# Instruction orders written out by hand for four engines in a fused graph kernel, up to the first layer

## The chip, the cores and the metric

The kernel runs on the 8 cores of one Trainium2 chip. Each core takes one of the 8 graphs of the batch and does all of its work alone; no core waits for another. The metric is the time of one execution in device microseconds, taken on the slowest of the 8 cores.

## The reference

```python
h = jnp.maximum(_layernorm(x, axis=-1), 0.0)
x = x + _L0_gnn_ref(h, adj, L0_gnn_U, L0_gnn_w_scale)
h = jnp.maximum(_layernorm(x, axis=-1), 0.0)
x = x + _L1_gnn_ref(h, adj, L1_gnn_W, L1_gnn_b, L1_gnn_gamma, L1_gnn_beta)

# _L0_gnn_ref, one step; W is adj, 2048 x 2048 for each graph
Ws = 0.5 * (W + jnp.swapaxes(W, -1, -2))
A = jax.nn.sigmoid(U @ U.T)                 # U is 2048 x 16, shared by all graphs
K = Ws * A[None, :, :]
deg = jnp.maximum(K.sum(axis=-1), EPS)
d = jax.lax.rsqrt(deg)
K = K * d[:, :, None] * d[:, None, :]
return w_scale * jnp.einsum('bnm,bmc->bnc', K, x)

# _L1_gnn_ref, three layers
hw = jnp.einsum('bnd,de->bne', h, W[l])
y = jnp.einsum('bji,bjd->bid', adj, hw) + b[l] + h
h = relu(layernorm(y) * gamma[l] + beta[l])
```

x is 2048 nodes by 64 channels in fp32, adj is 2048 by 2048 in fp32. All products stay in fp32 except the gate product U @ U.T, which is made of bf16 parts.

## The kernel before

A core has two stages. In the first it makes the gated symmetric matrix K and multiplies it with the normed x. In the second it runs three layers that multiply adj with h.

**Tiles.** The 2048 nodes are 16 tiles of 128. Because K is symmetric, only the upper triangle is computed from data: the host sends each row m of tiles (columns from tile m on) twice, once from adj (into `adjacency`, `Wt` in the code) and once from its transpose (into `k_upper`, `Kt`). A row is cut into chunks of 512 columns; the 40 pairs of row and chunk in the upper triangle are the **units** (0 to 3 are row 0, 4 to 7 row 1, and so on; 30 and 31 are row 9, 35 is the last of row 11, 36 is row 12, 39 is row 15). SyncE's queue loads the rows in order, with no wait ahead of them.

**What happens to a unit u.**
- a(u), the sum: `k_upper += adjacency`, on VectorE (line 604), or on GpSimd (line 556) for the 11 units in `AIDED`. It waits for the unit's transfer.
- g(u), the gate: TensorE multiplies the two bf16 factors into one of three PSUM banks (line 351). It waits for m(u-3), which frees the bank.
- s(u): ScalarE takes the sigmoid in that bank (line 487).
- m(u): VectorE multiplies `k_upper` with it and sums its columns into `row_sums` (line 614).

**The lower triangle** comes from 36 **turns**. A turn f is one or four 128x128 transposes on TensorE (line 362) into one of three banks, and then e(f), one or two copies on ScalarE into `adjacency`, with row sums (line 494). A turn waits for the m of its unit and for a free bank.

**Degrees.** When all columns of row n are there, VectorE sums them (sum_degree, line 623) and multiplies with the variance of x (bound_degree, line 628); GpSimd takes the power -1/2 (scale_root, line 560); VectorE scales the normed x of tile n with it (times_degree, line 638), which gives `degree_h` of tile n. After rows 7 and 15 GpSimd also takes eight powers at once (line 565).

**Contractions.** contract(s, p) multiplies tile s of `degree_h` with columns of half p of K (chunks 2p and 2p+1), on TensorE, in PSUM `acc`. It reads the part under the diagonal from `adjacency` (line 378) and the rest from `k_upper` (line 381), and waits for times_degree(s). There are 16 for each half. When those of half 0 are complete, ScalarE copies the result out (product_out, line 502) and TensorE turns it back in four transposes: leave(0), line 397.

**The first layer's norm.** leave(0) gives the first eight tiles of the new x. VectorE adds them to x (line 674), subtracts the mean (677), ScalarE squares (530), VectorE sums (683, 684), GpSimd takes the power (577), and VectorE scales (689), in two quarters of four tiles. Layer 0 may start with its first four steps when the first quarter is through, and the next four need the second.

**Layers.** A layer_step multiplies one tile of h with 1024 columns of adj (line 417), 4 matmul instructions. The lower rows of adj overwrite the turned tiles in `adjacency`; SyncE loads lower row m of half p when contract(m, p) is done, half 0 first. leave(1) comes behind the first two steps of layer 0.

**What sets the order.** Each engine runs its own list, and a list is made by a loop over the units with fixed distances. On TensorE g(u+2) comes first, then turns and contractions in turn; the contractions of row s stand 4 units behind the row's last unit (`LAG`), those of half 1 for s from 7 on (`LATER`) at the very end, and leave(0) behind the second of these. The lists of ScalarE, VectorE and GpSimd have similar loops (`TURNS_AT`, a(v+2) ahead of m(v), bound_degree at v-2, sum_degree at v-1, times_degree at v-3). Semaphores carry all waits, so the order in a list decides only what an engine does next and what stands behind a wait.

## Time and profile before

| | |
|---|---|
| time, median of 3 runs | 184.36 us (183.2 to 185.5) |
| the profiled execution's own time | 183.33 us |
| its span on the slowest core | 181.8 us (cores 180.9 to 181.8) |
| TensorE busy | 153.6 us, 85% of the span |
| VectorE, ScalarE, GpSimd busy | 101.0, 58.1, 45.5 us |
| moved by DMA | 27.46 MB |

The span runs from the first to the last instruction of the core. The profiled execution took 1.5 us more than that span, and lies 1.03 us under the median. Times within the trace are microseconds from the span's start. A fp32 matmul of the program is two matmul instructions in the trace.

### The profile page before, as it was taken

To read this page: it belongs to the slowest core of one execution; us is meant where nothing else is said; L and a number is where in the kernel's file an instruction comes from. 1 tells how busy PE (TensorE), PEld (TensorE's weight loads), DVE (VectorE), ACT (ScalarE), POOL (GpSimd) and SP (SyncE) were. 2 spreads that over 40 slices of the span, in tenths; PEclk is the share of its full clock that TensorE was granted. 3 is DMA by queue.
4 is the path that set the end of the run, shared out by engine and by line. 5 is a ranking of instruction groups with operands and counts; after the bars stand their busy time and mean duration, and the time that the engine had idled before them with its cause. 6 is when DMAs were issued, how large, how long until landed. Compare 5 with 4: busy or idle time off the path is not lost.

```text
span 181.8 us, 3103 instructions; the slowest of 8 cores (180.9 to 181.8 us)
## 1 busy us (share of the span) xinstructions
PE 153.6 (85%) x848; PEld 71.3 (39%) x848; DVE 101.0 (56%) x385; ACT 58.1 (32%) x193; POOL 45.5 (25%) x47
## 2 busy tenths in 40 slices
PE   0382298897979999999999999999999999999910
PEld 0250064353535533464333432433343435366610
DVE  3667595878878996273620245551045366017682
ACT  0665277778967894111100111100110110011000
POOL 2036213444533616230400030040004012002401
PEclk9999999999999999999999999999999999999985
DMA  4999999999999946999960000000000000000020
GB/s 69 244 314 333 341 338 345 322 329 304 321 306 309 252 41 213 356 322 351 243 256 6 0 0 0 4 0 0 0 0 0 4 2 0 0 4 0 0 87 29
DMA packets 12064, 27.46 MB, mean 151 GB/s; under 512 B 1808, under 2 KB 5136, under 8 KB 12048
## 3 DMA queue, kind: packets, MB, share of 16 engines
q1 hardware_dynamic: 12048, 27.27, 48.5%
q8 instruction: 7, 0.11, 0.3%
q14 instruction: 9, 0.07, 0.2%
HBM read 26.74 MB, written 0.52 MB: 150 GB/s over the span
## 4 chain that ended last, share of the span: by engine, by line
PE 60%; SPq 21%; DMA 9%; issue 3%; DVE 3%; ACT 1%; POOLq 1%; DVEq 0%; ACTq 0%
PE acc L417 42%; SPq L307 12%; DMA k_upper<-upper 9%; SPq L305 8%; PE acc L378 6%; PE gates L417 4%; PE turned L399 4%; PE acc L381 2%; PE turned L362 1%; DVE k_upper L614 1%; ACT adjacency L494 1%; PE turned L397 1%; POOLq L127 1%; DVE gates L657 0%; PE gates L351 0%
## 5 line engine op out<-in xcount | busy, mean ns | idle before, releaser
L417 PE MATMUL acc<-adjacency,k_upper 128*64 128x512 f32 (+1 forms) x384 | 77.2, 558 | 0.0
L417 PEld LDWEIGHTS acc<-adjacency,k_upper 128*64 128x64 f32 x384 | 27.8, 137 | 45.0 <-issue 42.7
L582 POOL TENSOR_TENSOR rstd<-variance,minus_half 128x8 f32<-128x8 f32 (+1 forms) x7 | 12.1, 1731 | 75.4 <-DVE variance L650 71.2
L710 DVE SCALAR_TENSOR_TENSOR k_upper<-turned,k_upper 128x64 f32<-128x64 f32 x48 | 7.5, 220 | 35.6 <-PE turned L399 35.5
L614 DVE SCALAR_TENSOR_TENSOR k_upper<-k_upper,gates 128x512 f32<-128x512 f32 (+3 forms) x40 | 23.8, 602 | 4.9 <-ACT gates L487 2.9
L494 ACT ACTIVATE adjacency<-turned 128x256 f32<-128x256 f32 (+1 forms) x64 | 23.1, 375 | 7.2 <-PE turned L362 5.0
L351 PE MATMUL gates<-u_right,u_left 128*128 128x512 bf16 (+3 forms) x40 | 14.8, 392 | 11.5 <-DVE k_upper L614 11.1
L487 ACT ACTIVATE gates<-gates 128x512 f32<-128x512 f32 (+3 forms) x40 | 20.6, 535 | 8.5 <-PE gates L351 8.5
L502 ACT ACTIVATE product_out<-acc 128x512 f32<-128x512 f32 (+1 forms) x8 | 4.5, 568 | 56.3 <-PE acc L417 50.1
L604 DVE TENSOR_TENSOR k_upper<-k_upper,adjacency 128x512 f32<-128x512 f32 (+3 forms) x29 | 18.2, 626 | 6.3 <-DMA k_upper<-upper 6.3
L381 PE MATMUL acc<-k_upper,degree_h 128*64 128x512 f32 (+3 forms) x80 | 21.4, 538 | 0.0
L556 POOL TENSOR_TENSOR k_upper<-k_upper,adjacency 128x512 f32<-128x512 f32 x11 | 16.2, 1472 | 18.9 <-DMA k_upper<-upper 18.9
L378 PE MATMUL acc<-adjacency,degree_h 128*64 128x512 f32 (+3 forms) x72 | 19.6, 535 | 0.7 <-DVE degree_h L638 0.6
L362 PE MATMUL turned<-ident,k_upper 128*128 128x128 f32 x120 | 19.3, 292 | 0.0
L362 PEld LDWEIGHTS turned<-ident,k_upper 128*128 128x128 f32 x120 | 14.3, 148 | 9.5 <-issue 8.7
L560 POOL TENSOR_TENSOR node_scale<-degree_times_variance,minus_half 128x1 f32<-128x1 f32 x16 | 8.8, 551 | 24.4 <-DVE degree_times_variance L628 21.1
L494 ACT ACTIVATION_READ_ACCUMULATOR adjacency<-turned 128x1 f32 x64 | 13.4, 209 | 0.0
L351 PEld LDWEIGHTS gates<-u_right,u_left 128*128 128x128 bf16 x40 | 3.9, 101 | 19.5 <-issue 19.4
L507 ACT ACTIVATE gates<-k_upper 128x512 f32<-128x512 f32 (+1 forms) x6 | 3.4, 566 | 25.4 <-DVE k_upper L719 25.4
L730 DVE TENSOR_TENSOR k_upper<-k_upper,rstd 128x512 f32<-128x512 f32 (+1 forms) x7 | 4.3, 617 | 9.0 <-POOL rstd L582 9.0
L381 PEld LDWEIGHTS acc<-k_upper,degree_h 128*64 128x64 f32 x80 | 7.2, 136 | 4.4 <-issue 3.2
L451 PE MATMUL turned<-ident_bf,adjacency 128*128 128x128 bf16 x16 | 2.0, 307 | 7.7 <-DVE adjacency L768 6.7
(65 smaller groups left out, 120.1 us busy)
## 6 DMA issues: line engine op xcount, KB each, us to landing
adjacency<-upper SPq DMA_DIRECT2D x10, 512.0 KB, 12.8
k_upper<-upper SPq DMA_DIRECT2D x10, 512.0 KB, 14.6
adjacency<-lower SPq DMA_DIRECT2D x8, 512.0 KB, 12.7
adjacency<-upper SPq DMA_DIRECT2D x2, 448.0 KB, 12.4
k_upper<-upper SPq DMA_DIRECT2D x2, 448.0 KB, 14.3
adjacency<-lower SPq DMA_DIRECT2D x2, 448.0 KB, 11.1
adjacency<-upper SPq DMA_DIRECT2D x2, 384.0 KB, 14.4
k_upper<-upper SPq DMA_DIRECT2D x2, 384.0 KB, 15.5
```

What stands on the lines that cost most here:

```text
L305: sp.dma_start(Wt[:, m, lo:hi], rows_of(upper, src, w)).then_inc(w_in[m][q], 16)
L307: sp.dma_start(Kt[:, at + lo:at + hi], rows_of(upper, src + P * w, w)).then_inc(w_in[m][q], 16)
L351: nc.tensor.matmul(gates[:, u % GATES, 0:unit_cols(m, c)], ul[:, m * P:(m + 1) * P], ur[:, n0:n0 + unit_cols(m, c)], start=True, stop=True ...
L362: t = nc.tensor.transpose(turned[:, f % TURNED, at:at + P], Kt[:, tile_at(m, n):tile_at(m, n) + P], ident[:, :])
L378: m = nc.tensor.matmul(acc[o:o + C, p, 0:lower], lhs, Wt[:, s, c * CH:c * CH + lower], start=False, stop=(s == T - 1), skip_group_check=True)
L381: m = nc.tensor.matmul(acc[o:o + C, p, lower:CH], lhs, Kt[:, unit_at(s, c):unit_at(s, c) + CH - lower], start=(s == 0), stop=(s == T - 1), ...
L417: m = nc.tensor.matmul(acc_of(n)[a * C:(a + 1) * C, :], h[l][:, j * C:(j + 1) * C], Wt[:, j, c * CH + k0 * P:c * CH + k1 * P], start=(j == ...
L487: nc.scalar.activation(gates[:, u % GATES, 0:n], gates[:, u % GATES, 0:n], ACT.Sigmoid).then_inc(gated, 1)
L494: copy = nc.scalar.activation(Wt[:, n, first * P:(first + k) * P], turned[:, f % TURNED, at:at + k * P], ACT.Copy, accum_out=rows[:, n, NC ...
L556: nc.gpsimd.tensor_tensor(Kt[:, at:at + n], Kt[:, at:at + n], Wt[:, m, lo:lo + n], ALU.add).then_inc(aid_summed, 1)
L604: nc.vector.tensor_tensor(Kt[:, at:at + n], Kt[:, at:at + n], Wt[:, m, lo:lo + n], ALU.add).then_inc(summed, 1)
L614: nc.vector.scalar_tensor_tensor(out=Kt[:, at:at + n], in0=Kt[:, at:at + n], scalar=1.0, in1=gates[:, u % GATES, 0:n], op0=ALU.mult, op1=A ...
```

## The change

The loops that placed gates, turns, contractions, sums and degree steps are replaced by four strings, one for each engine. A letter is one step, and the how-manieth of its kind is counted along the string: on TensorE `g` is a gate, `t` a turn, `0` and `1` the next contraction of half 0 or 1, `l` is leave(0). On VectorE `a` and `m` are the sum and the product of a unit, `s`, `b`, `t` the three degree steps, `v` the variance of x. On ScalarE `s` is a sigmoid, `e` a turn's copy, `q` the squares of x, `u` the second part of the left factor. On GpSimd `a` is a sum and `r` a root. The steps themselves, their waits and their number are the same, save that ScalarE's wait for the variance of x moves from turn 0 to turn 19, the first whose copy lands where the squares of x lie.

```diff
-    LAG = 4
-    LATER = 7
-    CONTRACT_AT = [[] for _ in range(NU + LAG)]
-    for s in range(T):
-        CONTRACT_AT[LAST[s] + LAG].append((s, (0, 1) if s < LATER else (0,)))
-    CONTRACT_AT[-1] += [(s, (1,)) for s in range(LATER, T)]
+    TENSOR_ORDER = ("ggggtgggtgtgttgtttgg110g0ggtg10ttgtgtg1g0ttggtt1g0ttgggtt01gggt10gttgtttgg01gt1g"
+                    "ttg0ggt0gt1t0tt0gt00001l11111")
...
-            for u in range(AHEAD):
-                gate(u)
-            turn_factor(0, 1)
-            pe.wait_ge(ident_made, 2)
-            for u in range(NU + LAG):
-                if u + AHEAD < NU:
-                    gate(u + AHEAD)
-
-                turns = list(range(turns_before(u), turns_before(u + 1))) if u < NU else []
-                shares = [(s, p) for s, halves in CONTRACT_AT[u] for p in halves]
-                for i in range(max(len(turns), len(shares))):
-                    if i < len(shares):
-                        contract(*shares[i])
-                        if shares[i] == (LATER + 1, 1):
-                            leave(0)
-                    if i < len(turns):
-                        turn(turns[i])
+            for kind, i in in_order(TENSOR_ORDER):
+                if (kind, i) == ("g", 2):
+                    turn_factor(0, 1)
+                    pe.wait_ge(ident_made, 2)
+                if kind == "g":
+                    gate(i)
+                elif kind == "t":
+                    turn(i)
+                elif kind == "l":
+                    leave(0)
+                else:
+                    contract(i, int(kind))
...
+                if f == OVER_SCRATCH:
+
+                    act.wait_ge(x_var_made, 1)
```

**TensorE, the end of the first stage.** Line 378/381 (382/385 after) are contractions, two matmuls where a half's chunks are read whole and more where the diagonal cuts them; 362 (366) are turns, 351 (355) gates, 397 (401) is leave(0). Before, from the gate of unit 38 on:

```order
L351 MATMUL gates<-u_right,u_left 128x256
L362 MATMUL turned<-ident,k_upper 128x128 x8
L351 MATMUL gates<-u_right,u_left 128x128
L378 MATMUL acc<-adjacency,degree_h 64x512 x2
L362 MATMUL turned<-ident,k_upper 128x128 x5
L378 MATMUL acc<-adjacency,degree_h 64x512 x2
L362 MATMUL turned<-ident,k_upper 128x128
L378 MATMUL acc<-adjacency,degree_h 64x512 x8
L381 MATMUL acc<-k_upper,degree_h 64x512 x4
L397 MATMUL turned<-ident,product_out 128x2x64 x4
```

and after:

```order
L355 MATMUL gates<-u_right,u_left 128x256
L366 MATMUL turned<-ident,k_upper 128x128 x4
L382 MATMUL acc<-adjacency,degree_h 64x128
L385 MATMUL acc<-k_upper,degree_h 64x384
L385 MATMUL acc<-k_upper,degree_h 64x512
L366 MATMUL turned<-ident,k_upper 128x128 x4
L382 MATMUL acc<-adjacency,degree_h 64x512 x2
L366 MATMUL turned<-ident,k_upper 128x128 x5
L382 MATMUL acc<-adjacency,degree_h 64x512 x2
L355 MATMUL gates<-u_right,u_left 128x128
L366 MATMUL turned<-ident,k_upper 128x128
L382 MATMUL acc<-adjacency,degree_h 64x512 x8
```

The contraction of tile 9 for half 1 now stands between turns 31 and 32; those of tiles 7 and 8 stand further up. Behind the last four contractions of half 0 there is one of half 1 (tile 10), then leave(0), then five (tiles 11 to 15); before, there were two, leave(0), and seven.

**VectorE, around row 9's sum** (384 columns, unit 30). Lines 604 (608 after) are sums, 614 (618) products, 623, 628, 638 (627, 632, 642) the degree steps. Before:

```order
L614 SCALAR_TENSOR_TENSOR k_upper,row_sums<-k_upper,gates 128x512 x2
L638 TENSOR_SCALAR degree_h<-degree_h,node_scale 128x64
L604 TENSOR_TENSOR k_upper<-k_upper,adjacency 128x384
L614 SCALAR_TENSOR_TENSOR k_upper,row_sums<-k_upper,gates 128x512
L623 TENSOR_REDUCE twice_degree<-row_sums 128x1
L604 TENSOR_TENSOR k_upper<-k_upper,adjacency 128x512
L628 SCALAR_TENSOR_TENSOR degree_times_variance<-twice_degree,x_variance 128x1
L632 TENSOR_SCALAR degree<-twice_degree 128x8
L614 SCALAR_TENSOR_TENSOR k_upper,row_sums<-k_upper,gates 128x512
```

and after:

```order
L618 SCALAR_TENSOR_TENSOR k_upper,row_sums<-k_upper,gates 128x512
L632 SCALAR_TENSOR_TENSOR degree_times_variance<-twice_degree,x_variance 128x1
L636 TENSOR_SCALAR degree<-twice_degree 128x8
L618 SCALAR_TENSOR_TENSOR k_upper,row_sums<-k_upper,gates 128x512
L627 TENSOR_REDUCE twice_degree<-row_sums 128x1
L642 TENSOR_SCALAR degree_h<-degree_h,node_scale 128x64
L632 SCALAR_TENSOR_TENSOR degree_times_variance<-twice_degree,x_variance 128x1
L608 TENSOR_TENSOR k_upper<-k_upper,adjacency 128x384
L618 SCALAR_TENSOR_TENSOR k_upper,row_sums<-k_upper,gates 128x384
```

The products of units 28 and 29, the degree steps of rows 7 and 8 up to bound_degree(8), and times_degree(7) moved from behind row 9's sum to ahead of it.

## Rows read from the trace of the kernel before

**Rows 1.** The page's head: busy time and the span in 40 slices.

```profile
PE 153.6 (85%) x848; PEld 71.3 (39%) x848; DVE 101.0 (56%) x385; ACT 58.1 (32%) x193; POOL 45.5 (25%) x47
...
PE   0382298897979999999999999999999999999910
...
PEclk9999999999999999999999999999999999999985
```

**Rows 2.** The chain that ended last, in order of time: start, us, what.

```profile
40.08 16.22 DMA k_upper<-upper
...
70.42 3.58 PE acc L378 x16
74.00 1.72 PE acc L381 x8
75.72 0.59 PE turned L397 x4
...
82.54 1.72 PE acc L417 x8
84.25 0.59 PE turned L397 x4
84.84 17.32 PE acc L417 x80
```

**Rows 3.** Busy time of each engine in stretches of the span.

```profile
25.00:56.40 31.40, 27.31 (x160) 14.51 (x159) 25.03 (x76) 25.29 (x103) 13.47 (x13) 1.00 1.00 321
56.40:70.40 14.00, 13.37 (x78) 6.28 (x74) 13.30 (x57) 11.64 (x52) 5.68 (x8) 1.00 0.70 167
82.50:172.90 90.40, 90.35 (x497) 37.76 (x493) 36.10 (x158) 8.05 (x15) 13.06 (x8) 1.00 0.13 41
```

**Rows 4.** Who waited for whom from 25 to 56.4 us: total, times, longest.

```profile
PE gates L351 <- DVE k_upper L614: 3.5, 4, 1.0
PE acc L378 <- DVE degree_h L638: 0.6, 2, 0.4
DVE k_upper L604 <- DMA k_upper<-upper: 3.3, 4, 1.0
DVE k_upper L614 <- ACT gates L487: 2.9, 4, 1.2
```

**Rows 5.** VectorE in order of time, around row 9's arrival.

```profile
54.81 0.85 DVE L638 TENSOR_SCALAR degree_h<-degree_h,node_scale 128x64 f32<-128x64 f32 x1
56.39 0.56 DVE L604 TENSOR_TENSOR k_upper<-k_upper,adjacency 128x384 f32<-128x384 f32 x1 [0.73 <-DMA k_upper<-upper]
56.87 0.68 DVE L614 SCALAR_TENSOR_TENSOR k_upper<-k_upper,gates 128x512 f32<-128x512 f32 x1
...
59.70 0.25 DVE L638 TENSOR_SCALAR degree_h<-degree_h,node_scale 128x64 f32<-128x64 f32 x1
```

**Rows 6.** The same for GpSimd.

```profile
54.34 1.27 POOL L556 TENSOR_TENSOR k_upper<-k_upper,adjacency 128x512 f32<-128x512 f32 x1
58.45 0.55 POOL L560 TENSOR_TENSOR node_scale<-degree_times_variance,minus_half 128x1 f32<-128x1 f32 x1 [2.83 <-DVE degree L632]
58.96 1.86 POOL L565 TENSOR_TENSOR degree_rsqrt<-degree,minus_half 128x8 f32<-128x8 f32 x1
```

**Rows 7.** The norm behind leave(0), on ScalarE and VectorE.

```profile
74.11 0.60 ACT L502 ACTIVATE product_out<-acc 128x512 f32<-128x512 f32 x1 [3.23 <-PE acc L378]
76.43 0.28 DVE L674 SCALAR_TENSOR_TENSOR x_residual<-turned,degree_out,x_residual 128x64 f32<-128x64 f32 x1 [2.37 <-PE turned L397]
81.11 0.43 DVE L689 SCALAR_TENSOR_TENSOR k_upper<-k_upper,rstd 128x256 f32<-128x256 f32 x1 [0.59 <-POOL rstd L577]
82.07 0.43 DVE L689 SCALAR_TENSOR_TENSOR k_upper<-k_upper,rstd 128x256 f32<-128x256 f32 x1 [0.54 <-POOL rstd L577]
```

**Rows 8.** Stretches in which the lower rows of adj arrive.

```profile
69.50:85.00 15.50, 15.50 (x87) 7.42 (x85) 6.79 (x39) 2.76 (x9) 5.25 (x6) 1.00 0.99 331
85.00:94.00 9.00, 9.00 (x44) 3.02 (x42) 5.06 (x25) 0.78 (x2) 1.99 (x2) 1.00 0.95 292
94.00:100.00 6.00, 6.00 (x31) 2.01 (x28) 0.00 (x0) 0.00 (x0) 0.00 (x0) 1.00 0.06 22
```

More of the change, by code:

```diff
@@ L93, in adjacency_mixer @@
                 TURN_NEEDS.append((UNITS.index((m + 1, c)), [(n, m, 2), (n + 1, m, 2)]))
-    TURNS_AT = [[] for _ in range(NU + 1)]
-    waiting = sorted(TURN_NEEDS, key=lambda turn: (turn[0], turn[1][0][0]))
-    for u in range(NU + 1):
-        for k in range(2):
-            if waiting and waiting[0][0] < u and (k == 0 or len(waiting) > 3 or LAST[waiting[0][1][0][0]] < u + 2):
-                TURNS_AT[u].append(waiting.pop(0)[1])
-    TURNS = [turn for at in TURNS_AT for turn in at]
-    def turns_before(u):
-        return sum(len(at) for at in TURNS_AT[:u])
+    TURNS = [turn for _, turn in sorted(TURN_NEEDS, key=lambda turn: (turn[0], turn[1][0][0]))]
+    OVER_SCRATCH = min(f for f, turn in enumerate(TURNS) for to, first, k in turn if to >= T - 4 and first + k > TC)
     def turns_needed(n):
@@ L115, in aided_before, with in_order @@
         return sum(v < u for v in AIDED)
-    LAG = 4
-    LATER = 7
-    CONTRACT_AT = [[] for _ in range(NU + LAG)]
-    for s in range(T):
-        CONTRACT_AT[LAST[s] + LAG].append((s, (0, 1) if s < LATER else (0,)))
-    CONTRACT_AT[-1] += [(s, (1,)) for s in range(LATER, T)]
+    TENSOR_ORDER = ("ggggtgggtgtgttgtttgg110g0ggtg10ttgtgtg1g0ttggtt1g0ttgggtt01gggt10gttgtttgg01gt1g"
+                    "ttg0ggt0gt1t0tt0gt00001l11111")
+    VECTOR_ORDER = ("mmammammvamamsbsbamttamammsbamtamammsbatmaammsbmtaammsbmatmmsbamtammsambmstbamta"
+                    "masbamtamsmabmastambamsatbsmbtsbtmstbt")
+    SCALAR_ORDER = ("ssssessqseseeesussesesseesseseessseeeessseesseesseessseeesseseesseesseseseeese")
+    GPSIMD_ORDER = ("aaaarrarararararaarrrrrrrrr")
+    def in_order(order):
+        seen = dict.fromkeys(order, 0)
+        for kind in order:
+            yield kind, seen[kind]
+            seen[kind] += 1
     ctx = ExitStack()
@@ L565, in degree_roots @@
                 nc.gpsimd.tensor_tensor(dis[:, mine], deg_half[:, mine], expo[:, mine], ALU.pow).then_inc(dis_made, 1)
-            for u in range(NU + 3):
-                if u in AIDED:
-                    add_transposed(u)
-                for n in range(T):
-                    if LAST[n] == u - 3:
-                        scale_root(n)
-                        if n % HT == HT - 1:
-                            degree_roots(n // HT)
+            for kind, i in in_order(GPSIMD_ORDER):
+                if kind == "a":
+                    add_transposed(AIDED[i])
+                else:
+                    scale_root(i)
+                    if i % HT == HT - 1:
+                        degree_roots(i // HT)
             for q in range(QUARTERS):
@@ L782, in _ @@
             right_side(1)
-            for u in range(2):
-                add_transposed(u)
-            for v in range(NU + 4):
-                if v + 2 < NU:
-                    add_transposed(v + 2)
-                for n in range(T):
-                    if LAST[n] == v - 2:
-                        bound_degree(n)
-                if v < NU:
-                    times_gate(v)
-                if v == 1:
-                    x_variance()
-                for n in range(T):
-                    if LAST[n] == v - 1:
-                        sum_degree(n)
-                    if LAST[n] == v - 3:
-                        times_degree(n)
+            own = [u for u in range(NU) if u not in AIDED]
+            for kind, i in in_order(VECTOR_ORDER):
+                if kind == "a":
+                    add_transposed(own[i])
+                elif kind == "m":
+                    times_gate(i)
+                elif kind == "s":
+                    sum_degree(i)
+                elif kind == "b":
+                    bound_degree(i)
+                elif kind == "t":
+                    times_degree(i)
+                else:
+                    x_variance()
             dve.wait_ge(const_in, 16 * 6)
```

31 lines of the change are left out of this document (15 added, 16 removed).

## The prediction

> **What bounds the kernel now.** I read the head of the page first. TensorE is the busiest engine, and from the seventh of the 40 slices on it is nearly always full; the granted clock stands at its upper digit until the last two slices [rows 1]. The chain of waits then says what that means for the end: from 70.42 us on the chain runs on TensorE without a break, through the last contractions, leave(0), and the three layers [rows 2]. The stretch table confirms it: from 82.5 to 172.9 us TensorE is busy for 90.35 of 90.40 us [rows 3]. Nothing in the layers waits, and the change touches no instruction in them. So whatever the change does is read off one moment, the start of layer 0, which is 82.54 us now [rows 2]. A microsecond there is a microsecond at the end.
>
> What sets 82.54? Work back. Ahead of it stand seven contractions, 76.31 to 82.54, or 6.23 us, 0.89 us each. Ahead of them leave(0), 0.59 us; then two contractions, 1.72 us, and the last four of half 0, which end at 74.00 [rows 2]. I call that end **X**. Layer 0 starts at X + 8.54 now. Before X, the stretch from 25 us (the first contractions are possible about then) holds 27.31 us of TensorE's work up to 56.4 and 13.37 us up to 70.4, where the last four start [rows 3]. That is 40.68 us of work in 45.4 us: **4.72 us idle**, 4.09 of it ahead of 56.4. Those idle times have a name: 3.5 us are gates that wait for VectorE to free a bank, 0.6 us contractions that wait for degree_h [rows 4]. VectorE in turn waited 3.3 us for transfers and 2.9 us for sigmoids in that stretch [rows 4]. From 56.4 to 70.4 VectorE is as full as TensorE, 13.30 of 14.00 us [rows 3].
>
> **The change, part by part.**
>
> *1. Fewer contractions behind half 0.* Three contractions of half 1 (tiles 7, 8, 9) go from the tail to places ahead of X, and leave(0) stands behind one contraction instead of two. Behind X there are now 0.89 us (tile 10), 0.59 us (leave), and five contractions, 4.45 us, in all 5.93 us. But another chain runs beside: the norm. leave(0) ended at 76.31, and the first quarter's scaling ended at 81.11 + 0.43 = 81.54 [rows 2, 7], 5.23 us later. Before, seven contractions (6.23 us) covered that by 1.0 us. Five cover 4.45 us, so TensorE will wait 0.78 us, and the cover is gone: the norm now ends last. Layer 0 starts at X + 0.89 + 0.59 + 5.23, with some 0.06 us for the signal, X + 6.77. Against X + 8.54 that is a **gain of 1.77 us**. Is product_out ready for leave(0)? It began 0.11 us behind X and took 0.60 [rows 7]; the one contraction takes 0.89, so it is, with 0.2 us to spare. The second quarter ends 0.96 us behind the first [rows 7] and is wanted only after four steps, 3.46 us by 17.32 / 80 x 16 [rows 2]: covered.
>
> *2. What the three contractions cost ahead of X.* They are 3 x 0.89 = 2.67 us of work that TensorE has to find room for between 25 us and X. With every idle microsecond as before, X would move out by 2.67 and parts 1 and 2 would lose 0.9 us together. If they all fall into idle time, they cost nothing.
>
> *3. The new interleaving.* It can only pay by taking TensorE's idle time away, or by pulling work ahead of 25 us. Write I for the idle time left between 25 us and the last four contractions, less the work pulled ahead of 25 us. The start of layer 0 then moves by 2.67 - 1.77 + (I - 4.72) = **I - 3.82 us**. This is the whole sum; I is its one unknown. No row shows I, so I bound it. From above: the same idle, I = 4.72, a loss of 0.90. From below: no idle, and in the stretch ahead of 25 us some turns of row 1 brought forward. The products of units 4 and 5 there wait behind x_variance and sum 6 now, and no longer will; three turns of about 0.45 us and their gates are 1.5 us at most. That is I = -1.5, a gain of 5.3.
>
> Why I take a value low between them. The idle times of rows 4 come from the loop: the product that frees a bank stood behind a sum whose transfer hadn't landed. The plainest place is row 9. VectorE stood still for 0.73 us until 56.39, with the products of units 28 and 29 queued behind that sum [rows 5], though both gates could be had. In the new list two products (0.69 us each with the read of the sums), sum and bound of rows 7 and 8 and times_degree(7) stand ahead of it, about 1.9 us of VectorE's work. The time is there: VectorE was idle for 31.40 - 25.03 = 6.4 us from 25 to 56.4 [rows 3]. So behind 56.4 VectorE has some 11.4 us where it had 13.3, and TensorE's gates and turns, which hang on it, can be done by about 68.5. On TensorE itself the second contraction of row 6, turns 24 to 26 and the gates 31 and 32 can come ahead of 56.4 (0.89 + 0.45 + 0.45 + 0.11 + 0.4, and half of the contraction then running, together some 2.7 us); there it has only 4.09 us of idle time to put them in, and contractions that now come two gates earlier in each row want some of that as well. I can't expect it all to be used: each row's chain of sum_degree, bound_degree, root on GpSimd (0.55 us [rows 6]) and times_degree is an exposure of about a microsecond, and TensorE's contractions now stand closer behind it. I take 1.5 us idle and 1.0 us pulled ahead of 25 us, **I = 0.5: a gain of 3.3 us**. Then the last four contractions start at about 68.9, X is 72.5 and layer 0 starts at 79.2.
>
> *4. The other engines and the queue.* SyncE's upper loads wait for nothing and keep their times. Lower rows of half 0 wait for contractions that now end earlier, so they start no later; the first large one wanted behind the second quarter is row 9, 13 steps into layer 0, or 79.2 + 11.3 = 90.5. Transfers run full from 69.5 to 85 and are over by 94 [rows 8], half 0 first (92 of the 120 tiles of 64 KB), so these are there by about 88. Half 1 is wanted behind 20 steps, later than 96. Cost nothing. The moved wait for x_variance on ScalarE (turn 19 instead of 0) has one answer, nothing. The degree powers of rows 8 to 15 are done well ahead of leave(0).
>
> **One rule against the change.** A times_degree that takes 0.25 us at 59.70 took 0.85 us at 54.81 [rows 5, 6]: it ended at 55.66, and GpSimd's sum of 1.27 us, begun at 54.34, ended at 55.61. At 59.70 GpSimd was in its power of 1.86 us, and times_degree was not held up. So GpSimd's sums hold VectorE, its powers don't. In the new list GpSimd goes straight from each root into a sum for rows 2 to 5, and the times_degree of that row follows, so it may meet such a sum each time. The Trainium skill, "SBUF — State Buffer", section "SBUF: two separate sides", says that the two engines share a port pair as an exclusive lock for a whole instruction. The trace agrees for the sums, with 0.85 against 0.25 us, and not for the powers.
>
> **The rivals.**
>
> *A, forecast: most idle time is used*, I between -0.2 and 1.3, gain 2.5 to 4.0, 180.4 to 181.9 us. For it: the idle has named causes, and the order removes them.
>
> *B, the stages pack nearly without a gap*, I about -0.8, gain 4.6, 179.8 us. For it: before 56.4 both engines have room at once. Against: VectorE would have to be done by 67.5.
>
> *C, the waits change their place.* GpSimd's sums hold times_degree as in the rule above: four to five times 0.6 to 1.0 us, some 3.5 us, take VectorE's 6.4 idle us down to 2.9, of which transfers claim their part; contractions closer behind times_degree wait where gates waited. Half of the old idle is left, I = 2.4, gain 1.4, 183.0 us.
>
> *D, the change doesn't do what its strings say at the end*: the norm stretches beyond 5.23 us when it starts earlier, because the transfers of lower rows, the degree powers or the second leave meet it, and the gain of part 1 is lost. 3.3 - 1.8 = 1.5, 182.9 us. Nothing in rows 7 or 8 speaks for it.
>
> *E, slower.* The lists are strict: a contraction that waits for times_degree(n) has the next gates behind it, so ScalarE and VectorE starve, which delays the next row's degree. The place is the pair of contractions at rows 2 to 8 in front of gates 16 to 34. With a wait of 1 us in each of seven rows beside 0.7 us that is left of the old idle, I = 7.7 and the time is 3.9 us longer, 188.3 us. It decides from I = 3.8 on for a loss at all and from 7.5 on for one over 2%. Against it: now such waits are 0.6 us in all [rows 4].
>
> **How the numbers follow.** The sum is made against the profiled execution, 183.33 us, which gives 180.0; the median of the runs is 1.03 us higher, so the time for comparison is 184.36 - 3.3 = **181.1 us**. Chances: A 0.50, B 0.22, C 0.14, D 0.06, E 0.08 (of that 0.05 over 2%). A measurement of this kernel can tell about 2%, 3.7 us, from no change. Faster by more needs I under 0.1: all of B and some 0.17 of A, 0.39. Slower by over 2%: 0.05. Within: 0.56. The range leaves out E and the far side of B: from 179.4 (gain 5.0, I = -1.2) to 183.6 (gain 0.8, below C and D).
>
> **What would show each step.** Part 1: behind leave(0) five contractions in about 4.4 us, then a wait of 0.6 to 0.9 us of TensorE for the norm, and first quarter 5.2 us behind leave(0). Part 3: idle of TensorE from 25 us to the last four contractions near 1.5 us instead of 4.72; X near 72.5; VectorE through units 28 and 29 when row 9 lands at 56.3. Layer 0 at 79.2, and from there 90.4 us of full TensorE as before, with no transfer waited for. The prediction is wrong if new waits of TensorE for line 642 add up beyond 2 us, if the norm takes longer, or if the layers, of which I say that nothing changes, do.

## The result and the profile after

The changed kernel takes 186.83 us, the median of four runs (186.04 to 187.53), beside 184.71 us for the kernel before in the same comparison (183.2 to 185.5). The ratio is **1.0153, with a 95% interval from 1.011 to 1.0197**: slower by 1.5%, where 1.8% faster was forecast. It lies outside the range (179.4 to 183.6) and on its wrong side. Executions counted as disturbed are left out of every comparison here, so one run below has no ratio and a few ratios rest on few executions.

The head of the page after (the slowest core, span 185.5 us) answers to [rows 1]:

```profile
PE 155.0 (84%) x848; PEld 71.1 (38%) x848; DVE 107.5 (58%) x385; ACT 58.2 (31%) x193; POOL 44.0 (24%) x47
...
PE   0283768768979989998999999999999999999920
...
PEclk9998599999999999999999999999999999999995
```

The instructions are as many as before on each engine, and VectorE is busy for 6.5 us longer with them. TensorE reads 7 6 8 7 6 8 in slices 5 to 10, where [rows 1] has 2 9 8 8 9 7, and its unbroken nines begin with slice 20 instead of 13; slice 19 holds the wait for the norm. The chain of waits after answers to [rows 2]: start, us, what.

```profile
75.53 3.85 PE acc L382 x17
...
80.04 0.64 PE turned L401 x4
...
85.47 0.43 DVE k_upper L693
...
86.04 1.94 PE acc L421 x8
```

Layer 0 starts at 86.04 us, 3.50 later than 82.54. leave(0) starts at 80.04, and the one contraction ahead of it takes 0.89, so X is 79.15 instead of the 72.5 that I named. The chain now passes through VectorE (L693) ahead of the layer: the norm ends last, as forecast. The stretches of after, which answer to [rows 3] (us, then busy time and count of TensorE, its weight loads, VectorE, ScalarE, GpSimd; granted clock; DMA share; GB/s):

```profile
25.00:56.40 31.40, 24.93 (x140) 12.51 (x140) 27.69 (x73) 22.72 (x88) 12.83 (x14) 1.00 0.99 320
...
25.00:75.40 50.40, 42.62 (x237) 20.84 (x235) 43.73 (x132) 35.90 (x144) 18.46 (x22) 1.00 0.94 291
86.00:176.50 90.50, 90.46 (x496) 37.93 (x496) 36.50 (x158) 7.47 (x14) 13.37 (x9) 1.00 0.07 22
```

The layers are as full as before, 90.46 of 90.50 us. All of the loss lies ahead of 75.4 us, where the last four contractions start 5.0 us later than before (70.4); the new end gives some 1.6 us of that back. TensorE is idle for 50.40 - 42.62 = 7.8 us from 25 us to the last four contractions, at full clock. Before, it was 4.72 and I had forecast 1.5. From 25 to 56.4 TensorE does 2.4 us less work than before while VectorE is busy for 2.7 us more.

The stretch ahead of 25 us belongs to the account, before (core 4) and after (core 7, the slowest of each):

```profile
10.00:25.00 15.00, 7.51 (x32) 3.90 (x30) 10.13 (x26) 7.92 (x17) 6.48 (x5) 1.00 0.99 333
```

```profile
10.00:25.00 15.00, 9.33 (x43) 5.43 (x41) 10.46 (x23) 9.06 (x24) 5.40 (x4) 0.77 0.99 325
```

TensorE does 1.8 us more there, so work was pulled ahead of 25 us, as forecast. From 10 us to the last four contractions it works 9.33 + 42.62 = 51.95 us instead of 7.51 + 40.68 = 48.19, and stands idle for 13.45 us instead of 12.21. The new lists thus moved idle time from ahead of 25 us to behind it and added 1.2 us, while the work grew by 3.8 us: 2.67 for the three contractions, and 1.1 that no row here divides further. The clock is not what lengthened it: core 4 of the same execution, at full clock throughout, works 52.03 us up to there.

**What VectorE does with its time.** Who made VectorE wait, first in the kernel before (10 to 82 us), then after (10 to 85): total us, times, longest.

```profile
DVE k_upper L604 <- DMA k_upper<-upper: 6.3, 7, 2.0
DVE k_upper L614 <- ACT gates L487: 2.9, 4, 1.2
DVE k_upper L614 <- POOL k_upper L556: 1.8, 1, 1.8
DVE degree_h L638 <- POOL node_scale L560: 0.6, 1, 0.6
DVE twice_degree L623 <- ACT adjacency L494: 0.5, 2, 0.3
```

```profile
DVE k_upper L618 <- POOL k_upper L563: 2.3, 2, 1.7
DVE degree_h L642 <- POOL node_scale L567: 2.0, 5, 0.7
DVE k_upper L618 <- DVE k_upper L608: 1.7, 10, 0.2
DVE twice_degree L627 <- DVE k_upper L618: 1.4, 8, 0.2
DVE k_upper L618 <- ACT gates L486: 1.3, 3, 1.0
...
DVE twice_degree L627 <- ACT adjacency L496: 1.2, 2, 1.0
...
DVE k_upper L608 <- DMA k_upper<-upper: 0.3, 1, 0.3
```

The transfer waits went, as forecast: 6.3 to 0.3. Two kinds that hardly stood in the list before are new: roots, and VectorE waiting **for itself**, 18 times. VectorE in order of time, where the old list stood still for row 9 [rows 5], and some stretches ahead of it:

```profile
36.15 0.69 DVE L608 TENSOR_TENSOR k_upper<-k_upper,adjacency 128x512 f32<-128x512 f32 x1
36.76 0.68 DVE L618 SCALAR_TENSOR_TENSOR k_upper<-k_upper,gates 128x512 f32<-128x512 f32 x1
...
39.80 1.18 DVE L642 TENSOR_SCALAR degree_h<-degree_h,node_scale 128x64 f32<-128x64 f32 x1 [0.51 <-POOL node_scale L567]
...
54.26 1.18 DVE L642 TENSOR_SCALAR degree_h<-degree_h,node_scale 128x64 f32<-128x64 f32 x1
55.35 1.80 DVE L608 TENSOR_TENSOR k_upper<-k_upper,adjacency 128x512 f32<-128x512 f32 x1
...
58.64 0.69 DVE L608 TENSOR_TENSOR k_upper<-k_upper,adjacency 128x512 f32<-128x512 f32 x1
59.51 0.69 DVE L618 SCALAR_TENSOR_TENSOR k_upper<-k_upper,gates 128x512 f32<-128x512 f32 x1 [0.17 <-DVE k_upper L608]
...
61.23 0.25 DVE L642 TENSOR_SCALAR degree_h<-degree_h,node_scale 128x64 f32<-128x64 f32 x1
61.50 0.56 DVE L608 TENSOR_TENSOR k_upper<-k_upper,adjacency 128x384 f32<-128x384 f32 x1
```

and GpSimd beside it:

```profile
38.80 0.90 POOL L567 TENSOR_TENSOR node_scale<-degree_times_variance,minus_half 128x1 f32<-128x1 f32 x1 [4.09 <-DVE degree_times_variance L632]
39.67 1.26 POOL L563 TENSOR_TENSOR k_upper<-k_upper,adjacency 128x512 f32<-128x512 f32 x1
...
54.12 2.49 POOL L563 TENSOR_TENSOR k_upper<-k_upper,adjacency 128x512 f32<-128x512 f32 x2
```

Three things are to be seen. The root ends, GpSimd goes into a sum at once (39.67), the times_degree that waited for the root starts 0.13 us later and ends when that sum does: 1.18 us instead of 0.25. With two sums in a row (54.12 to 56.61) it costs twice, and VectorE's own sum at 55.35 takes 1.80 us. Next, a product behind its *own* sum starts 0.87 us behind it (58.64 to 59.51), and one behind another unit's sum 0.61 us (36.15 to 36.76): a dependent neighbour of this kind costs 0.26 us, of which 0.17 shows as a wait. The new list has 30 dependent neighbours, 12 of them a sum with its product, and 18 show a wait; the old one has 5 and shows none. Last, row 9's sum comes at 61.50 with no transfer wait, where it came at 56.39. VectorE, not the transfer, is late.

An account from the rows, 10 us to layer 0. Freed: transfers 6.0, sigmoids 1.6, in all 7.6 us. Spent: times_degree takes 9.6 us in 16 instead of 6.0, so 3.6; dependent neighbours 3.1 as waits and 18 x 0.09 = 1.6 of lost overlap; roots 1.4; turns' copies 0.7; GpSimd's sums 0.5; VectorE's sums 18.6 instead of 18.2, so 0.4. That is 11.3, and 3.7 more than was freed, beside the 3.50 us of layer 0. Small groups are left out, so the closeness is partly luck, but the order of sizes is plain.

TensorE's side, 10 to 85 us:

```profile
PE gates L355 <- DVE k_upper L618: 5.0, 9, 1.8
PE acc L385 <- DVE degree_h L642: 4.8, 5, 1.7
PE turned L366 <- DVE k_upper L618: 2.5, 5, 1.0
PE acc L382 <- DVE degree_h L642: 0.6, 2, 0.3
```

and in the kernel before, from 10 us on:

```profile
PE gates L351 <- DVE k_upper L614: 11.1, 10, 2.6
```

Contractions wait 5.4 us for degree_h instead of 0.6 [rows 4], gates and turns 7.5 us for VectorE instead of 11.1. The waits have for the most part changed their place. Are those for degree_h cause or symptom? And is it the clock? Cores 0 and 1 of the same execution say no to the second: they were granted full clock from 10 to 40 us, and lose all the same (core 0, columns as above):

```profile
10.00:25.00 15.00, 10.65 (x51) 6.26 (x49) 11.94 (x27) 9.93 (x30) 5.63 (x5) 1.00 1.00 328
25.00:40.00 15.00, 11.20 (x62) 5.25 (x60) 12.91 (x33) 10.32 (x38) 6.22 (x7) 1.00 0.99 327
```

3.8 us are idle in the second 15, and layer 0 starts at 84.95. Core 4 had full clock from 10 to 80 us in both profiles, and its layer 0 starts at 85.06 instead of 82.31 by the same view. Over the eight cores it starts at 83.7 to 86.0, before at 81.4 to 82.3.

### The profile page after: what moved, and what is told of

Its sections match the earlier page's. It is cut to its first block, busy times and chain, and to the rows that moved or that the text cites. A ratio compares the mean times of both kernels' runs of the same rounds, so it can differ in the third digit from the quotient of the medians.

```text
span 185.5 us, 3103 instructions; the slowest of 8 cores (183.2 to 185.5 us)
## 1 busy us (share of the span) xinstructions
PE 155.0 (84%) x848; PEld 71.1 (38%) x848; DVE 107.5 (58%) x385; ACT 58.2 (31%) x193; POOL 44.0 (24%) x47
## 4 chain that ended last, share of the span: by engine, by line
PE 60%; DVE 12%; issue 9%; DMA 7%; ACT 4%; SPq 2%; POOL 2%; DVEq 1%; POOLq 1%; ACTq 0%
PE acc L421 41%; DMA k_upper<-upper 7%; PE acc L382 5%; PE gates L421 4%; PE turned L403 4%; DVE k_upper L618 4%; PE acc L385 3%; DVE k_upper L608 2%; PE turned L366 2%; ACT adjacency L496 2%; DVE degree_h L642 2%; ACT gates L486 1%; SPq L309 1%; DVE x_residual L678 1%; SPq L311 1%
## 5 line engine op out<-in xcount | busy, mean ns | idle before, releaser
L588 POOL TENSOR_TENSOR rstd<-variance,minus_half 128x8 f32<-128x8 f32 (+1 forms) x7 | 12.1, 1729 | 75.4 <-DVE variance L654 71.2
L608 DVE TENSOR_TENSOR k_upper<-k_upper,adjacency 128x512 f32<-128x512 f32 (+3 forms) x29 | 18.6, 646 | 0.3 <-DMA k_upper<-upper 0.3
L567 POOL TENSOR_TENSOR node_scale<-degree_times_variance,minus_half 128x1 f32<-128x1 f32 x16 | 9.5, 593 | 37.7 <-DVE degree_times_variance L632 33.2
L563 POOL TENSOR_TENSOR k_upper<-k_upper,adjacency 128x512 f32<-128x512 f32 x11 | 14.4, 1320 | 12.4 <-DMA k_upper<-upper 12.4
L642 DVE TENSOR_SCALAR degree_h<-degree_h,node_scale 128x64 f32<-128x64 f32 x16 | 9.6, 604 | 2.4 <-POOL node_scale L567 2.0
```

The lines of the kernel that those rows point to most:

```text
L563: nc.gpsimd.tensor_tensor(Kt[:, at:at + n], Kt[:, at:at + n], Wt[:, m, lo:lo + n], ALU.add).then_inc(aid_summed, 1)
L588: nc.gpsimd.tensor_tensor(kept(rstd[:, p, :], n), mine, expo[:, 0:mine.shape[1]], ALU.pow).then_inc(rstd_made, 1)
L608: nc.vector.tensor_tensor(Kt[:, at:at + n], Kt[:, at:at + n], Wt[:, m, lo:lo + n], ALU.add).then_inc(summed, 1)
L642: nc.vector.tensor_scalar(mine, mine, 0.0, scale[:, n:n + 1], ALU.max, ALU.mult).then_inc(dh_made, 1)
```

## The experiments

Theories: **port**, GpSimd's sums hold times_degree; **neighbours**, dependent pairs in VectorE's list; **strict TensorE list**, my rival E; **the end**, part 1 doesn't pay. All ratios are to the kernel before on the same chip.

First four runs. **The end alone** is part 1 on the kernel before. **The new VectorE list alone** is the kernel before with the new VECTOR_ORDER and ScalarE's wait at turn 19. **The old one put back** is the changed kernel with VectorE's old order (only the variance of x stands three products later than it did). **Pairs apart** is the changed kernel with 25 of the 30 neighbours parted by exchanging letters.

```diff
-    LATER = 7
+    LATER = 10
-                        if shares[i] == (LATER + 1, 1):
+                        if shares[i] == (LATER, 1):
```

> The kernel before with only part 1 of the change: contractions of half 1 go to the end from tile 10 on instead of 7, and leave(0) stands behind the first of them, with six in all behind half 0. By the sum of the prediction, the layers start 1.77 us sooner behind the end of half 0, and three contractions, 2.67 us, have to find room ahead of it, where from 56 us on TensorE has only 0.6 us idle: if none fits in, the time is 0.9 us longer (ratio 1.005); if all do, 1.8 us shorter (0.990). Behind the tail TensorE waits about 0.8 us for the norm in either case. I expect 1.000 to 1.005.

> The kernel before, with only VectorE's new list (and ScalarE's wait for the variance at turn 19, which that list needs). TensorE, ScalarE and GpSimd keep the old order. Theory V: VectorE loses as in the changed kernel, ratio to before 1.015 to 1.03, VectorE's waits for itself near 3 us. Theory T: near 1.00, since TensorE's list is the old one.

```diff
-    VECTOR_ORDER = ("mmammammvamamsbsbamttamammsbamtamammsbatmaammsbmtaammsbmatmmsbamtammsambmstbamta"
-                    "masbamtamsmabmastambamsatbsmbtsbtmstbt")
+    VECTOR_ORDER = ("mamammamvsabmamtamamsbmamtammsabmamtmamsabmmtamsabmmtamsabmmtamsabmmtamsabmamtsa"
+                    "bmamtsabmamtsabmamtsabmsbmtsbmtsbtsbtt")
```

> The changed kernel, with VectorE's list alone put back to the old loop's order (the variance of x stays behind the product of unit 4, which the other new lists need). Theory V: the loss sits in VectorE's new list, where dependent instructions stand next to each other (30 such pairs against 5 in the old order, some 0.17 us each) and where times_degree meets GpSimd's sums (about 1 us each, six rows). Then this kernel is faster than the changed one by 4 us or more and at or below the kernel before: ratio to before 0.98 to 1.00, first gate-to-degree stage over by 75 us, few 0.17 us waits of VectorE. Theory T: the loss sits in TensorE's new list (contractions that wait for degree_h, 5.4 us in the changed kernel, with gates queued behind them). Then it stays: ratio 1.01 to 1.02.

```diff
+    VECTOR_ORDER = ("mmamammmvaammssbbatmtaammmsabmtaammmsabtmaammsmbtaammsmbatmmsabmtammasmmbstbatam"
+                    "masabmtammsabmastambamsatbsmbtstmbstbt")
```

> The changed kernel, with VectorE's list changed only by swaps of neighbours, so that an instruction no longer stands right behind the one whose result it needs: 5 such pairs instead of 30. Everything else is the changed kernel's. If the latency between neighbours is the main loss, the 0.17 us waits go (some 4 us of VectorE's time), and the time falls by 2 to 4 us: ratio to before 0.995 to 1.005. If the meetings with GpSimd's sums are the main loss, times_degree stays at 1.2 us in rows 1 to 6 and the time falls by under 1.5 us: ratio 1.008 to 1.015.

The end alone: 1.0032 [0.999, 1.0075], as expected. Its layer 0 shows the norm as the last to come, with 0.90 us of wait, and leave(0) 6.02 us ahead of it, as after has 6.00:

```profile
79.18 0.65 PE L397 MATMUL turned<-ident,product_out 128*128 128x128 f32 x4
...
85.20 1.94 PE L417 MATMUL acc<-adjacency,k_upper 128*64 128x512 f32 x8 [0.90 <-DVE k_upper L689]
```

The VectorE list alone: 1.0392 [1.0334, 1.0449]. The old list put back: 1.111 [1.1022, 1.1198], far worse than either whole. Both lie outside everything that I had expected of them. In the second, who waits on TensorE and on VectorE, 10 to 110 us:

```profile
PE acc L385 <- DVE degree_h L642: 13.9, 5, 4.6
...
DVE k_upper L618 <- ACT gates L486: 27.5, 14, 4.6
```

A contraction early on TensorE whose times_degree is late on VectorE stops gates, and VectorE then waits for sigmoids. This is rival E's circle in full, in two lists that don't fit. So the lists are coupled, and exchanging one of them alone doesn't tell what it is worth in its own set. Pairs apart: 1.0124 [1.0055, 1.0194], not told from the change itself. The self-waits fell, but the exchanges brought times_degree closer behind its root, and the wait came back there: 7.3 us in 12 times for the root, 2.0 in 5 in the changed kernel. What the pairs cost by themselves is not shown by it.

**The port.** Four versions of the changed kernel. In the first, GpSimd waits ahead of each sum for times_degree of its latest root. In the second, this wait and the pairs apart go together. In the third, times_degree goes to ScalarE, as a Relu with a scale for each row, behind the root. The fourth has GpSimd's old order, in which the sums from unit 14 on stand one root earlier.

```diff
+            roots = 0
...
+                    if roots:
+                        pool.wait_ge(dh_made, roots)
...
+                    roots = i + 1
```

> The changed kernel with one added wait on GpSimd: a sum that stands behind the root of row n waits until VectorE's times_degree(n) is done. VectorE's, TensorE's and ScalarE's lists are untouched. Theory P (the meetings on the shared port are the main loss): times_degree falls from 1.18 us to 0.25 us in rows 1 to 6, VectorE gains some 5.5 us ahead of row 9, and the time falls by 3 us or more, to a ratio of 0.985 to 1.000 against the kernel before. Rival S (the root's latency and the strict lists are the main loss, or GpSimd's sum then holds VectorE's next sum instead): times_degree is short but the time falls by under 1 us, ratio above 1.008.

> The wait on GpSimd of the first of these runs together with the swapped neighbours of the earlier one (dependent pairs 5 instead of 30). Theory P with latency second: both gains add, ratio 0.975 to 0.992. If swapped neighbours only turn the 0.17 us waits into waits for the root (7.3 us of them in the earlier run), it lies within 0.5% of the run with the wait on GpSimd alone.

```diff
+                elif kind == "d":
+                    act.wait_ge(scale_made, i + 1)
+                    mine = dh[:, i * C:(i + 1) * C]
+                    nc.scalar.activation(mine, mine, ACT.Relu, scale=scale[:, i:i + 1]).then_inc(dh_made, 1)
```

> The changed kernel with times_degree moved from VectorE to ScalarE (one activation, relu of the scaled tile), placed in ScalarE's list two steps behind the last step that it can't do without. VectorE then neither waits for a root nor meets GpSimd's sum in times_degree. Theory P and the rival of root latency both expect a gain here, P of 5.5 us of VectorE's time, the rival of the 2.0 us of waits for roots; together the time falls by 4 us or more, to 0.975 to 0.995 against before. If only TensorE's strict list counts, it stays above 1.008.

```diff
-    GPSIMD_ORDER = ("aaaarrarararararaarrrrrrrrr")
+    GPSIMD_ORDER = ("aaaarraararararararrrrrrrrr")
```

> The changed kernel with GpSimd's list alone put back: each sum one place earlier against the roots (the sum of unit 14 ahead of the root of row 2, and so on). Theory P: a sum is then done before its root where its data is there, and the next one's transfer is often still out when times_degree comes, so fewer meetings (two to four instead of seven) and a time 1.5 to 3 us shorter than the changed kernel, ratio 1.000 to 1.008. If roots now come later by a sum of 1.27 us and contractions wait for them, the time is as long as the changed kernel's or longer: 1.015 and up.

> The changed kernel with GpSimd's old list, the same kernel as before under a new name, with more rounds, since two of its eight cores started layer 0 at 84.2 and 85.5 us and the other six at 81.1 to 82.1, where all cores of the changed kernel lie at 83.7 to 86.0. Theory P (sums that follow a root at once meet times_degree): with the sum ahead of the root the meetings go on most cores, and the time is 1.5 to 3 us shorter than the changed kernel's, ratio to before 0.998 to 1.008. If a late transfer in front of a root costs as much on the slowest core, the ratio is 1.008 to 1.015.

The wait: **1.0084** [1.0048, 1.012], where theory P expected 1.000 at most. The line of times_degree says that the meetings are gone, minimum, median and longest in ns:

```profile
L646 DVE TENSOR_SCALAR degree_h<-degree_h,node_scale x16: 245/253/255, 27.3 to 76.2; 128x64 f32<-128x64 f32 x16
```

and the waits (10 to 84 us) what came in their place: TensorE waits for degree_h 1.3 us instead of 5.4, but longer for gates, and VectorE's products wait 4.6 us for GpSimd's delayed sums instead of 2.3.

```profile
PE gates L355 <- DVE k_upper L622: 6.1, 9, 2.6
...
PE acc L385 <- DVE degree_h L646: 1.0, 1, 1.0
```

```profile
DVE k_upper L622 <- POOL k_upper L563: 4.6, 4, 1.6
```

Taking away 4 us of waits for degree_h gave some 1.3 us of time, so I read them as mostly a symptom of a late VectorE. GpSimd's old order gives 1.0043 [0.999, 1.0097] in its second run, but from three of twelve executions: all twelve lie at 183.0 to 190.2 us, with a median of 186.47 beside 183.96 for the kernel before, and in the profiled one the eight cores start layer 0 anywhere from 80.8 to 85.5 us. The first run, at 183.67 to 187.12, has no ratio. What this order gains in the changed kernel is therefore not shown. The wait and the pairs apart together: 1.0216 [1.0157, 1.0276], worse than the wait alone and against the expected sum of gains; root waits are 7.4 us in 12 there. On ScalarE: 1.0864 [1.0789, 1.094], since ScalarE now stands still for each root (21.8 us in 15 times, up to 3.3) and the sigmoids queue behind.

**A VectorE list with neighbours parted and roots given time**: one sum right ahead of its own product instead of 12, 17 dependent pairs in all. It ran with the new GpSimd order, with that order and the wait, and with the old GpSimd order. The wait on the kernel before is a control.

```diff
+    VECTOR_ORDER = ("mmammammvaammsbsbaamttammmsbaamtammmsbatmaammsbmtaammsbmatmmsbaamtmmasmbmstbaamt"
+                    "masbaamtmasmbmastambamsatbsmbtsbtmstbt")
```

> The same list of VectorE without the wait on GpSimd: times_degree and the sums still meet. If the meetings cost what the run with the wait showed (about 0.7% of the time), this is that much slower than the run before it in this call: 0.998 to 1.010.

> The changed kernel with GpSimd's sum waiting for times_degree of the row before, and VectorE's list with sums moved ahead of the place where they are needed: 1 sum stands right before its product instead of 12, and some of them fill the gap between bound_degree and times_degree, in which VectorE waited for the root. Against the run with that wait alone (ratio 1.008) it saves up to 1.7 us of neighbour waits and 2.0 us of root waits of VectorE: ratio 0.99 to 1.003 if VectorE is the bound ahead of row 9; no gain, 1.005 to 1.012, if the wait for GpSimd's later sums takes that back.

> That list of VectorE with GpSimd's old list. Best of both by theory P: few meetings, few neighbour waits. 0.985 to 1.000 if no core is caught behind a late transfer; 1.005 if one is.

> The kernel before, with GpSimd's sum behind a root waiting for times_degree of that row. In the kernel before three times_degree met a sum (0.85 to 1.02 us instead of 0.25), while VectorE had idle time ahead of row 9. If meetings cost only where VectorE is the bound, this changes little: 0.997 to 1.003. If the wait delays sums that products wait for, up to 1.01.

List alone 1.0052 [1.0021, 1.0082], with the wait 1.0052 [1.0026, 1.0079], with the old GpSimd order **1.0005** [0.9965, 1.0044]. The control is 0.998 [0.9943, 1.0017]. So VectorE's list by itself takes away two thirds of the loss (1.0153 to 1.0052), and the two intervals don't touch (each is taken beside the kernel before, on its own chip). With this list the meetings cost nothing that can be measured: with and without the wait the ratio is the same, though times_degree takes up to 1.27 us without it and 0.26 with it. The last step, to 1.0005, lies within the noise. The loss is gone with two strings changed, VectorE's and GpSimd's, and TensorE's is not among them.

**What is left.** Call the version at 1.0005 the mended one. Three contractions of the end are put back in it; the new GpSimd order goes alone onto the kernel before; the contractions of rows 2 to 7 move one place down the mended version's TensorE list. Then the mended version ran once more, on one chip beside the one with the end put back.

```diff
-    TENSOR_ORDER = ("ggggtgggtgtgttgtttgg110g0ggtg10ttgtgtg1g0ttggtt1g0ttgggtt01gggt10gttgtttgg01gt1g"
-                    "ttg0ggt0gt1t0tt0gt00001l11111")
+    TENSOR_ORDER = ("ggggtgggtgtgttgtttgg110g0ggtg10ttgtgtg1g0ttggtt1g0ttgggtt01gggt10gttgtttgg0gtgtt"
+                    "g0ggt0gtt0tt0gt000011l1111111")
```

> The best kernel so far (changed kernel, VectorE's list with sums ahead, GpSimd's old list, 1.0005) with part 1 undone on TensorE: contractions of tiles 7 to 9 for half 1 back in the tail, leave(0) behind the second of nine. The sum of the prediction says that part 1 gives 1.8 us when the three contractions fit into idle time and costs 0.9 when they don't. If they fit, this run is slower than the best one by about 1%: 1.005 to 1.010. If the end of half 0 comes earlier by what they took, it is level or faster: 0.995 to 1.002.

> The kernel before, with GpSimd's new list alone: roots of rows 2 to 6 ahead of the sum that stood ahead of them. By theory P, sums that follow a root at once meet times_degree only where it comes within 1.3 us behind the root; in the old list of VectorE it comes about 2 us behind bound_degree, so some meet. VectorE has slack, so 1.000 to 1.008. If it is 1.01 or more, GpSimd's list is a cost by itself and not only together with VectorE's.

```diff
-    TENSOR_ORDER = ("ggggtgggtgtgttgtttgg110g0ggtg10ttgtgtg1g0ttggtt1g0ttgggtt01gggt10gttgtttgg01gt1g"
+    TENSOR_ORDER = ("ggggtgggtgtgttgtttgg110g0ggtgt10tgtgtgg1t0tggttg1t0tgggttg01ggtg10ttgtttggg01t1g"
```

> The best kernel so far with the contractions of rows 2 to 7 moved one place down TensorE's list, so that a gate or a turn whose operands are there goes ahead of a contraction that waits for times_degree. If TensorE's strict list holds the gain, its waits for degree_h (3 to 4 us on the slowest core) fall by half and so does the time by 1 to 2 us: 0.988 to 0.996. If they only turn into waits elsewhere, 0.998 to 1.005.

> The changed kernel with VectorE's list with sums ahead and GpSimd's old list, with the moved tail. By the earlier runs 0.998 to 1.004 against before. The prediction's part 1 says that it is faster than the next one by up to 1.8 us (1%).

> The same with the tail undone: nine contractions behind half 0, leave(0) behind the second. If part 1 is a loss (the three contractions don't fit ahead of the end of half 0, and TensorE then waits 0.9 us for the norm), this run is faster than the one before it by 0.9 us (0.5%) or more: 0.992 to 0.997. If the earlier difference was the chip's, both lie within 0.3% of each other.

The end undone: 0.9938 [0.99, 0.9976], faster than I had expected in either case. On one chip, it is 0.9973 [0.9938, 1.0007] and the mended version 0.9989 [0.9954, 1.0024]. They differ by 0.2%, less than either interval. GpSimd's new order alone: 1.0269 [1.0222, 1.0315]. No times_degree meets a sum there (0.25 us in all 16) and nobody waits for one. The cost lies in GpSimd's own queue: a root waits for its row's bound, and the sum behind it is wanted by a product. VectorE's products wait 10.4 us for such sums, in 6 times, up to 2.1, instead of 1.8 before. GpSimd in order of time:

```profile
35.41 0.55 POOL L568 TENSOR_TENSOR node_scale<-degree_times_variance,minus_half 128x1 f32<-128x1 f32 x1 [5.41 <-DVE degree_times_variance L635]
35.93 1.68 POOL L564 TENSOR_TENSOR k_upper<-k_upper,adjacency 128x512 f32<-128x512 f32 x1
```

Contractions later: 1.026 [1.0195, 1.0326], where I had expected 1.005 at most. TensorE hardly waits for degree_h any more (0.5 us), but 12.3 us for VectorE elsewhere, where the mended version's second profile has 6.3:

```profile
PE turned L366 <- DVE k_upper L618: 6.2, 3, 3.8
PE gates L355 <- DVE k_upper L618: 6.1, 6, 2.5
```

That speaks against the strict TensorE list as the cause: easing it by one place costs some 2.6%. Whether another easing would pay is not shown. In the mended version, the chain of its slowest core:

```profile
75.69 0.64 PE turned L401 x4
...
81.11 0.44 DVE k_upper L693
...
81.68 1.94 PE acc L421 x8
```

X is 75.69 - 0.89 = 74.80 and layer 0 comes 6.88 behind it. Over its eight cores layer 0 starts at 80.2 to 81.7, so that I, worked out by the sum (I - 3.82 against 82.54), is 1.5 to 3.0.

## Why the prediction was wrong, step by step

**What bounds the kernel, and the one moment to read.** Right. The layers are full in both, the loss at layer 0 (3.50 us on the slowest core of each profile) accounts for the span's 3.7.

**Part 1, the end.** Right in mechanism and size: X + 6.77 forecast, X + 6.89 measured, a wait of 0.91 us against 0.78, the norm 85.90 - 80.68 = 5.22 behind leave(0) against 5.23. Rival D is out. Behind X it was worth 8.54 - 6.89 = 1.65 us, 1.77 by forecast; with the 2.67 us ahead of X the two together were to lose 0.9 us where no idle time takes the work up, and the end alone gave 1.0032, 0.6 us. A gain from it was not shown in any pair of runs.

**Part 3, the term that failed: I = 0.5.** By the sum, I was 3.50 + 3.82 = **7.3**. Read off the rows it is 6.0: 7.8 us idle behind 25 us (forecast 1.5), less 1.8 us pulled ahead (forecast 1.0). The rest is mostly a term that the sum put at nothing: TensorE's work itself grew by 1.1 us beyond the three contractions. The step that failed is "The time is there: VectorE was idle for 31.40 - 25.03 = 6.4 us". The idle was there, and the list did shorten its causes, the transfers and sigmoids, by 7.6 us from 10 us on. What I left out is that the list's own neighbourhood has a price: 0.26 us for a dependent pair that waits (which no row I read priced, and 25 more such pairs stood in the order), root waits, and the sums of GpSimd, in all 11.3 us by the account above. VectorE, busy for 27.69 of 31.40 us instead of 25.03 [rows 3], then had less room than TensorE, and what frees banks came late. The runs show this at the level of lists: with sums moved ahead in VectorE's list the ratio is 1.0052 instead of 1.0153, and with GpSimd's old order besides 1.0005. The single prices come from the trace and are not each shown by a run.

**The rule against the change.** The rows had 0.85 against 0.25 us [rows 5, 6], and after has 1.18. I put it in rival C at 3.5 us; 3.6 us was measured (9.6 - 6.0). Taking the meetings away led from 1.0153 to 1.0084, some 1.3 us (on two chips, each against the kernel before, and the intervals overlap a little), and to no gain at all with the better VectorE list (1.0052 twice). The Trainium skill, "SBUF — State Buffer", section "SBUF: two separate sides", says that the later of the two engines blocks fully until the first has finished. The trace agrees in each meeting of times_degree with a sum (1.18 to 1.27 us), and not for the powers: at 61.23 times_degree takes 0.25 us beside a power of 1.65 us that began at 60.94. Rival C was right that contractions would wait where gates waited. Its 183.0 us failed because it took its 3.5 us out of idle time that other prices also claimed.

**Rival E** named the sign and nearly the size (I = 7.7, 188.3 us; measured 7.3 and 186.8), and its sign, waits of TensorE for line 642 beyond 2 us, came with 5.4. That it came so near is luck: its mechanism is seen in full only where lists don't fit (1.111). In the mended version moving contractions down the list made things worse, and in the changed kernel taking 4 us of these waits away gave 1.3. The row that I held against it, 0.6 us of such waits, told of the old lists and not of new ones.

**Rival B and forecast A.** The mended version comes within 1.0 us of the forecast on its best cores, 80.2 against 79.2 us. But the eight cores differ by 1.5 us and the slowest one decides; in time it is 0.9989, no gain.

**Other engines and the queue.** Transfers cost nothing, as said. For GpSimd I weighed only what it does to VectorE; that a root which waits for its bound can hold up the sum behind it, and so products, has no term in my sum. Alone the new order cost 2.7% on the kernel before (1.0269). What it costs in the changed kernel is not shown: the old order's 1.0043 there rests on three executions.

Open: how the 1.5% divides between port, neighbours and GpSimd's queue exactly, since the mends don't add (two of them made 1.0216), and whether the end gains or loses 0.2%. A list without any dependent pair wasn't tried. TensorE's and ScalarE's new lists were never exchanged for the old ones in the changed kernel, so it stays open whether they gain or lose something beside the other two. The best version seen, at 0.9938 and 0.9973, isn't clearly faster than the kernel before.

## What to carry to other kernels

When an order is written out to remove waits from one engine, price the new neighbours on the others first: count, in the printed order, the instructions that directly follow what they need, and the meetings of the two engines that hold each other up. Swapping single letters afterwards is no cure by itself; here it brought the waits back at the roots. Idle time of a nearly full engine is no room for a whole list of edits; each may fit, and all together make it the bound. Change coupled lists together, and judge by the slowest core.

## What was not expected of the hardware

A product starts 0.87 us behind a 512-wide sum on which it depends, instead of 0.61 behind another; the wait of 0.17 us in it stands 18 times in one kernel, 10 times ahead of a product and 8 times ahead of a sum of degrees. times_degree takes 1.18 to 1.27 us beside GpSimd's sum and 0.25 otherwise, and VectorE's sum of 512 then 1.80 instead of 0.69. A product, whose gates lie in PSUM, isn't held: it takes 0.69 us in the middle of two sums of GpSimd.

```profile
13.32 0.69 DVE L618 SCALAR_TENSOR_TENSOR k_upper<-k_upper,gates 128x512 f32<-128x512 f32 x1 [1.73 <-POOL k_upper L563]
```

```profile
11.89 2.48 POOL L563 TENSOR_TENSOR k_upper<-k_upper,adjacency 128x512 f32<-128x512 f32 x2 [9.76 <-DMA k_upper<-upper]
```

TensorE's granted clock stood at full speed (2.4 GHz) in the layers of the changed kernel on all eight cores. Ahead of them it fell to half (1.2 GHz) for some us on five cores, after stretches in which TensorE had waited: on core 7 at 17 us, after it had stood idle from 16 to 17. Yet cores 0 and 1, at full clock from 10 to 40 us, start layer 0 at 84.95 and 84.80, in the middle of the eight.
